# A decoder layer with top-k attention: the verdict's arithmetic ahead of the pick, and two moves in ScalarE's order

**Profiler page.** One profiled execution on the slowest core, in us unless ns is written; L12 is line 12 of the kernel. 1 busy time (PEld: TensorE's weight loads), 2 busy tenths in 40 slices (PEclk: granted clock), 3 DMA queues, 4 the chain that ended last, 5 costly groups with the idle time before them and its releaser, 6 DMA issues.

```text
span 1984.9 us, 36191 instructions
## 1 busy us (share of the span) xinstructions
PE 1542.5 (78%) x9826; PEld 1052.6 (53%) x9826; DVE 1471.0 (74%) x3706; ACT 1506.8 (76%) x3759; POOL 304.4 (15%) x1060
## 2 busy tenths in 40 slices
PE   4566566666888888878888888888768989888991
PEld 2344343544455555545555555455435656556891
DVE  3888989888899999879889888798974323452525
ACT  4888878887899998878899988888955444554670
POOL 1111111111111111111111111111100000030116
PEclk8677778787899999979999999899879999999996
DMA  3000000000001000000010001000000024211334
GB/s 109 9 14 11 9 19 15 12 9 25 19 18 28 20 20 17 25 25 17 18 38 20 20 18 35 15 18 12 20 9 12 22 88 164 89 60 41 102 101 129
DMA packets 58210, 71.90 MB, mean 36 GB/s; under 512 B 6288, under 2 KB 51088, under 8 KB 57744
## 3 DMA queue, kind: packets, MB, share of 16 engines
q1 hardware_dynamic: 54928, 61.11, 10.1%
q0 software_dynamic: 3072, 8.39, 1.4%
HBM read 50.47 MB, written 19.01 MB: 35 GB/s over the span
## 4 chain that ended last, share of the span: by engine, by line
PE 34%; issue 23%; DVE 20%; ACT 16%; POOL 3%; DVEq 2%; DMA 1%; ACTq 0%; POOLq 0%; SPq 0%
PE sc L585 5%; PE bank_b L755 5%; PE bank_a L576 4%; PE ox_ps L599 4%; ACT side_unused L872 4%; PE pt L591 4%; DVE next L1100 3%; DVE ps_sb L1135 3%; DVE below L1089 3%; ACT s_sb L864 3%; PE sc L840 2%; DVE neg_max L1144 2%; ACT px_sb L895 2%; ACT side L876 2%; ACT ps_T L901 2%
## 5 line engine op out<-in xcount | busy, mean ns | idle before, releaser
L872 ACT ACTIVATE side_unused<-s_sb,neg_cut 128x512 bf16<-128x512 f32 x512 | 366.9, 741 | 2.1 <-POOL neg_cut L470 2.1
L1144 DVE TENSOR_REDUCE neg_max<-sc 128x1 f32<-128x512 f32 x256 | 163.9, 681 | 140.4 <-PE sc L585 140.4
L591 PE MATMUL pt<-ident,ps_sb 128*128 128x128 f32 x1024 | 154.1, 296 | 105.1 <-ACT px_T L907 59.6
L1135 DVE SCALAR_TENSOR_TENSOR ps_sb<-s_sb,found,ps_sb 128x512 f32<-128x512 f32 x256 | 181.4, 745 | 72.5 <-ACT ps_sb L885 37.9
L895 ACT ACTIVATE px_sb<-sc,neg_max 128x512 f32<-128x512 f32 x256 | 174.9, 696 | 60.6 <-DVE neg_max L1144 60.0
L864 ACT ACTIVATE s_sb<-sc 128x512 f32<-128x512 f32 x256 | 152.2, 610 | 88.2 <-PE sc L585 87.6
L591 PEld LDWEIGHTS pt<-ident,ps_sb 128*128 128x128 f32 x1024 | 120.2, 150 | 155.7 <-issue 95.7
L876 ACT ACTIVATE side<-s_sb,neg_cut 128x512 bf16<-128x512 f32 x256 | 185.0, 737 | 18.2 <-POOL neg_cut L454 18.0
L907 ACT COPY px_T<-pt 128x512 f32<-128x512 f32 x256 | 140.6, 609 | 64.2 <-PE pt L591 62.6
L885 ACT ACTIVATE ps_sb<-s_sb,neg_top 128x512 f32<-128x512 f32 x256 | 173.2, 739 | 0.0
L591 PE MATMUL pt<-ident,px_sb 128*128 128x128 f32 x1024 | 150.9, 290 | 26.6 <-ACT px_sb L895 19.5
(11 more groups left out here) (224 smaller groups left out, 3232.3 us busy)
## 6 DMA issues: line engine op xcount, KB each, us to landing
ws_pair<-w_self SPq DMA_DIRECT2D x96, 128.0 KB, 2.0
wx_pair<-w_cross SPq DMA_DIRECT2D x96, 128.0 KB, 2.0
x_pages<-blank SPq DMA_DIRECT2D x3, 1664.0 KB, 14.2
x_page<-x_pages SPq DMA_DIRECT2D x39, 128.0 KB, 2.1
y_rows<-y_page SPq DMA_DIRECT2D x39, 128.0 KB, 1.7
w_gu<-w_gate_up SPq DMA_DIRECT2D x8, 512.0 KB, 4.9
x_T<-xT SPq DMA_DIRECT2D x4, 512.0 KB, 3.9
x_res<-x SPq DMA_DIRECT2D x4, 512.0 KB, 4.1
```

What stands on the lines that cost most here:

```text
L591: last = nc.tensor.transpose(bank[:, c * P:(c + 1) * P], probs_tile[:, c * P:(c + 1) * P], ident[:])
L872: ins = nc.scalar.activation(side_unused[:, i, :], s_sb[:, j, i, :], ACT.Sign, bias=neg_cut[:, j, c, i:i + 1], scale=1.0, accum_out=sides[ ...
L1135: nc.vector.scalar_tensor_tensor(out=ps_sb[:, i, :], in0=s_sb[:, g % RING, i, :], scalar=found[:, g % RING, 1, i:i + 1], in1=ps_sb[:, i, : ...
L1144: nc.vector.tensor_reduce(neg_max[:, k:k + 1], sc[h][:], AX.X, ALU.max, negate=True).then_inc(max_ready, 1)
```

**Starting point.**

| what | value |
|---|---|
| time, median of 3 runs | 1984.24 us (1980.55 to 1984.39) |
| the profiled execution's own time; its span | 1986.69 us; 1984.9 us |
| busy over the span | TensorE matmul 1542.5, VectorE 1471.0, ScalarE 1506.8, GpSimd 304.4 us |
| busy in 60 to 600 us (mostly self attention alone) | TensorE 365.0, VectorE 468.3, ScalarE 449.9, GpSimd 86.3 of 540 us |
| busy in 600 to 1250 us (self and cross together) | TensorE 557.3, VectorE 572.7, ScalarE 594.5, GpSimd 99.0 of 650 us |
| ScalarE idle before the third cut's first counts, `side` L876, whole span | 18.2 us over 256, of which 18.0 us ended by GpSimd's `neg_cut` |

**Computes.**

```python
k_top = max(1, int(SPARSITY * n))                 # 51 of 512
topk_vals, _ = jax.lax.top_k(dots, k_top)
thresh = topk_vals[..., -1:]
dots = jnp.where(dots >= thresh, dots, mask_value)
v = jax.nn.relu(v)
attn = jax.nn.softmax(dots, axis=-1)
...
x = _layernorm(x + _L0_attn_ref(x, L0_attn_W_qkv, L0_attn_W_out, L0_attn_b_out), axis=-1)
x = _layernorm(x + _L0_xattn_ref(x, ctx_768, ...), axis=-1)
x = _layernorm(x + _L0_ffn_ref(x, ...), axis=-1)
```

**Change tried.** In `judge`, GpSimd's first three operations now wait only until VectorE has written the four sums of the cut, and the wait for `found` stands ahead of the fourth operation. In ScalarE's loop the two turned cross copies of a step now come after the second cut's first two counts instead of after all four, and the first exponential of the next self group comes before the last two turned self copies instead of after them.

```diff
             def judge(g):
 
                 j = g % RING
-                alone(pool, found_ready, g + 1)
+                pool.wait_ge(below_step, 4 * GT * g + 10)
+                if g:
+                    pool.wait_ge(ok_ready, g)
                 TS(p_tmp[:, 4, :], cut_sum[:, j, :], 2.0 / CUT, float(T), ALU.mult, ALU.add).then_inc(ok_step, 1)
                 pool.wait_ge(ok_step, 3 * g + 1)
                 TT(p_tmp[:, 5, :], p_tmp[:, 4, :], sides[:, j, 2, :], ALU.add).then_inc(ok_step, 1)
...
                 pool.wait_ge(ok_step, 3 * g + 3)
                 if g:
                     pool.wait_ge(ok_summed, g)
+                alone(pool, found_ready, g + 1)
                 TT(row_ok[:], p_tmp[:, 4, :], found[:, j, 0, :], ALU.mult).then_inc(ok_ready, 1)
...
                 if cut is not None:
-                    for i in range(GT):
-                        count(cut, 1, i)
+                    count(cut, 1, 0)
+                    count(cut, 1, 1)
                 if crossing is not None:
                     copy_turned_cross(2 * crossing)
+                if cut is not None:
+                    count(cut, 1, 2)
+                    count(cut, 1, 3)
...
                     exp_cross(2 * crossing + 1, 0)
                     exp_cross(2 * crossing + 1, 1)
+                if soon is not None:
+                    exp_self(soon, 0)
                 if old is not None:
                     copy_turned_self(old, 2)
                     copy_turned_self(old, 3)
...
                 if soon is not None:
-                    exp_self(soon, 0)
                     exp_self(soon, 1)
```

**Effect.** New time over old: 1.0195, so slower.

The changed kernel takes 2022.32 us (median of 4 runs, 2020.75 to 2023.49) against 1984.32 us before (4 runs, 1980.55 to 1984.65): ratio 1.0195, with a 95% interval from 1.0178 to 1.0213. It is 38 us slower. The profiled execution took 2020.75 us, its span is 2019.0 us.

A forecast was written before the change was run, and what follows sets the result against it. It took ScalarE, the fullest engine, and its chain of waits through TensorE in 39 overlapped steps as the bound. 1984 + 17 (27 idle less 10 absorbed) - 7 (verdict) = 1994 us, 8 times in 10 between 1974 and 2010 us.

The forecast's parts named there:

- The gap itself: Overlapped steps 25 to 63, ScalarE before the third cut's counts: idle 1.0 us in even, 0.4 us in odd steps, 27 us.
- 10 us of it absorbed: ScalarE's waits for VectorE's maxima, about 20 us over 39 steps: half, 10 us, taken off the idle time, net plus 17 us.
- TensorE's earlier banks count nothing: TensorE in the overlapped steps: 40.0 us of waits for copies shrink, but it waits 29.8 us for exponentials anyway; counted zero.
- Idle time as the measure: Overlapped steps: the loss was counted as ScalarE's added idle time, 19 x 1.0 + 20 x 0.4 = 27 us, before absorption.
- The verdict's arithmetic ahead of the pick, minus 7 us: Verdict after the pick about 0.94 us shorter, counted where the reciprocal root queues behind it, eight normalisations: minus 7 us.
- The moved exponential gains nothing: ScalarE's exponential moved forward only delays the copies behind it: nothing gained.

**Why the prediction was wrong.**

It forecast 1994 us, between 1974 and 2010 us, and the kernel took 2022.3 us. It had the direction and the gap on ScalarE right. It failed where it let half of the gap be absorbed, and where it booked TensorE's trade of one wait for another at zero.

The main cause is the move of ScalarE's two turned cross copies: moved alone they made the kernel 38.0 us slower (2022.28 against 1984.26 us), and with them put back, all else of the change in place, it took 1982.33 us. They had filled the time that GpSimd needs to work out the third cut, the threshold for ScalarE's next counts.

- **The gap itself: right.** Forecast were 27 us of idle ScalarE, 1.0 us in even and 0.4 us in odd steps; measured were 0.95 and 0.46 us in the steps looked at, 25.0 us over 35 of the 39 overlapped steps. Over the whole span ScalarE's wait for the third cut rose from 18.0 to 46.7 us, by 28.7 us.
- **10 us of it absorbed: wrong.** The forecast let the gap eat half of about 20 us that ScalarE already waited for VectorE's maxima. That wait shrank by 4.4 us (20.8 to 16.4 us), and others grew: for the inverse sums that TensorE spreads by 9.6 us, for TensorE's scores by 3.4 us.
- **TensorE's earlier banks count nothing: wrong, and the largest missing term that a run measured.** The forecast saw that TensorE, which gets the banks `pt` back earlier, would save its wait for the copies only to wait for the exponentials, and booked zero. But in the passage looked at a wait of 1.74 us and one of 0.97 us, with work in between, became one of 0.33 us and one of 3.35 us, and behind that the granted clock stood at half for most of the next 6.67 us: the same 32 matmuls took 6.67 instead of 3.98 us. Over the 35 steps the mean granted clock fell from 0.96 to 0.92. With TensorE kept busy in that wait by matmuls that nothing reads, the kernel took 2012.53 us: 9.8 us come back though ScalarE waited as long for the new cut, 25.0 us.
- **Idle time as the measure: too simple.** With an exponential of later use put into the gap, 19 us of idle time went there, of which 11.2 us came back at other waits, and the kernel was only 8.9 us faster. With the scaling of the cross keys put there, work that stood ahead of the cross exponentials anyway, 8.9 us of idle time went and the kernel was 16.5 us faster. This speaks for lateness as the cost: TensorE's next scores wait for cross exponentials that come 0.95 us late in even steps.
- **The verdict's arithmetic ahead of the pick, minus 7 us: right in size, wrong in place, so the size was luck.** Alone it brought 6.7 us. The forecast put the gain at eight normalisations, where the reciprocal root queues behind the verdict, and said that elsewhere TensorE asks later. In the 35 overlapped steps it brought 1.2 us, and VectorE's waits for the root there did not fall (10.8 to 11.5 us). The gain lies where self attention runs alone: from group 4 to group 24 the time went from 399.8 to 394.0 us, and TensorE's waits for the verdict from 51.5 to 42.3 us.
- **The moved exponential gains nothing: consistent.** Verdict and exponential together took 1982.33 us, the verdict alone 1977.58 us; the single runs overlap, so what it costs stays open.

Of the 38 us about 10 are shown to be TensorE's half clock. In the kernel with TensorE kept busy the 35 steps still took 29.0 us longer than before, and ScalarE's longer waits there are 25.0 us for the new cut and 6.7 us for TensorE's scores, less 4.7 us for the maxima. This is an account and not a cause: how the rest divides between ScalarE's idle time and other consequences of the late exponentials was not separated, as no kernel with both the gap closed and TensorE kept busy was run.

**What to carry to other kernels.**

An operation that only seems to wait its turn may be hiding the latency of another engine: before moving it, ask what runs in its place while that engine works. To fill such a gap, take work that already stands ahead of the next hand-over, not work from behind it. And moving a wait of TensorE from one place to another is not free: two short waits joined to a long one can cost the clock for the burst that follows.

**What the runs showed of the hardware.**

The granted clock fell behind TensorE's long waits for ScalarE, but a shorter wait was no safeguard. In the passage shown, the clock behind a wait of 0.97 us was 1.00; behind one of 3.35 us it was 0.55 on average over the next 6.67 us. Matmuls without a purpose, 1.91 us of them put into that wait, kept the eight turns behind it at 1.11 instead of 1.97 us; one such filler in each even overlapped step brought 9.8 us back. Yet two steps later in the kernel before, the eight turns behind a wait of 1.74 us for the copies ran at half clock and took 1.94 us, where they had taken 1.12 us behind a wait of the same length:

```profile
1110.59 1.94 PE L591 MATMUL pt<-ident,ps_sb 128*128 128x128 f32 x8 [1.74 <-ACT px_T L907]
```

```profile
1110.40:1113.80 3.40, 3.21 (x10) 2.44 (x11) 3.26 (x9) 3.40 (x10) 1.22 (x6) 0.50 0.00 0
```

What sets these two passages apart no run here shows. Over the 35 steps the mean granted clock was 0.96 in the kernel before, 0.92 in the changed one and 0.95 with the filler. With two levels, full and half, these means come to some 68, 142 and 88 us at half clock, an estimate from the means and the lengths of the stretches (849.0, 888.1 and 878.0 us).
